# Attention over a paged cache in float32: scores of every second head from rounded parts, and the order of work around them

### What does this kernel compute?

```python
def reference(x, pages, lengths, condition, Wq, Wk, Wv, Wo, q_norm_w, k_norm_w, k_cache, v_cache, weights):
    # x: 32 sequences x 32 tokens x 512; 32 query heads of 128, 8 key heads; 16 pages of 32 cached keys per sequence
    q = rope(rmsnorm((x @ Wq.T).reshape(32, 32, 32, 128), q_norm_w), pos)
    k = rope(rmsnorm((x @ Wk.T).reshape(32, 32, 8, 128), k_norm_w), pos)
    v = (x @ Wv.T).reshape(32, 32, 8, 128)
    k_all = concatenate([k_cache[pages].reshape(32, 512, 8, 128), k], axis=1)     # 544 keys
    v_all = concatenate([v_cache[pages].reshape(32, 512, 8, 128), v], axis=1)
    scores = einsum('bqhd,bkhd->bhqk', q, repeat(k_all, 4, axis=2)) / sqrt(128)
    scores = where(valid, scores, -1e30)          # cached keys at or past the sequence's length are masked
    o = einsum('bhqk,bkhd->bqhd', softmax(scores), repeat(v_all, 4, axis=2)).reshape(32, 32, 4096)
    x = x + o @ Wo.T
    return x + einsum('bct,bcd->bdt', x, weights[condition])
```

### What does the change do?

Heads with an odd number (every second unit, "rounded") get their scores from three matmuls of rounded parts, in two halves of 272 keys: six matmuls in place of two. The parts are new work: GpSimd casts the unit's keys to `k_hi`, VectorE subtracts for `k_lo`; ScalarE rounds two heads of queries at once to `q_hi` four units ahead, VectorE subtracts for `q_lo`. Even heads are computed as before. On GpSimd a step now runs the normalisation of u-5 first, then the key cast of u, then the value gather of a unit further back by one; the transposes and the value product on TensorE lag by 4 and 5 units (3 and 4 before), the reciprocal by 4 (3 before). `prob` has 8 slots in place of 4. SyncE reloads a key buffer after the batch's last low part and the scores of its last even head, where it waited for the scores of its last head. The diff, cut to its core:

```diff
+EVERY = 2
...
@@ -586,14 +587,18 @@
     s = Scope(nc)
     sb, sem = s.sb, s.sem
     with s.ctx:
-        NS = 4
+        NS, NPN = 8, 4
...
+        k_hi = sb("k_hi", [P, 2, KEYS], F32R)
+        k_lo = sb("k_lo", [P, 2, KEYS], F32R)
+        q_hi = sb("q_hi", [P, 2, GROUP // EVERY, P], F32R)
+        q_lo = sb("q_lo", [P, 2, GROUP // EVERY, P], F32R)
...
         prob = sb("prob", [P, NS, KEYS])
-        pn = sb("pn", [P, NS, KEYS])
+        pn = sb("pn", [P, NPN, KEYS])
...
@@ -642,9 +648,13 @@
 
             return u.per(TRIP, plus)
 
+        def splits(u, plus=0):
+
+            return u.per(EVERY, plus)
+
+        def rounded(u):
+
+            return u.slot(EVERY) == EVERY - 1
 
         def places(h):
 
@@ -653,9 +663,31 @@
         FIRST = (NPG + 1) // 2
         AT = 512 - FIRST * PSIZE
 
-        def scores(i):
-
-            return SP_[i].rearrange("p a c -> p (a c)")[:, AT:AT + KEYS]
+        def scores(u):
+
+            if rounded(u):
+                return SP_[u.slot(2)][:, :, 0:HALF]
+            return SP_[u.slot(2)].rearrange("p a c -> p (a c)")[:, AT:AT + KEYS].rearrange("p (a c) -> p a c", a=2)
+
+        def halves(ap):
+
+            return ap.rearrange("p (a c) -> p a c", a=2)
+
+        def part_slot(u):
+
+            return (u.j // EVERY) % 2
+
+        def head_keys(par, h):
+
+            return k_raw[:, par, places(h), h * PSIZE:(h + 1) * PSIZE]
+
+        def split_out(buf, u):
+
+            return buf[:, part_slot(u), :].rearrange("p (n c) -> p n c", c=PSIZE)
+
+        def group_queries(par, h):
+
+            return q_raw[:, par, h * P:(h + GROUP) * P].rearrange("p (e c) -> p e c", c=P)[:, EVERY - 1:GROUP:EVERY, :]
 
         block = s.ctx.enter_context(nc.Block())
 
@@ -684,7 +716,10 @@
...
-                    wait(sp, s_done, before(1))
+                    wait(sp, qlo_done, before(GROUP))
+                    wait(sp, klo_done, before(EVERY))
+                    if EVERY > 1:
+                        wait(sp, s_done, before(1) - 1)
                     load_fresh(nc, sh, kq_f, par, b)
                     load_pages(par, page)
                     wait(sp, fpv_done, before(GROUP))
@@ -698,17 +733,30 @@
             def step(u):
                 if u.within(UNITS):
                     par, h = (u.j // HK) % 2, u.j % HK
-                    if h == 0:
+                    if rounded(u):
+                        wait(pe, klo_done, splits(u, 1))
+                    elif h == 0:
                         wait(pe, k_in[par], trips(u) * (16 * PLACES))
-                        wait(pe, q_in[par], trips(u) * 16)
+                    if u.slot(GROUP) == 0:
+                        wait(pe, qlo_done, groups(u, 1))
                     wait(pe, max_done, u.n(-1))
-                    first, cols = places(h).start, slice(h * PSIZE, (h + 1) * PSIZE)
-                    out = scores(u.slot(2))
-                    for at, many in ((0, FIRST), (FIRST, NPG - FIRST)):
-                        mm = nc.tensor.matmul(out[:, at * PSIZE:(at + many) * PSIZE], q_raw[:, par, h * P:(h + 1) * P],
-                                              k_raw[:, par, first + at:first + at + many, cols], start=True, stop=True)
+                    if rounded(u):
+                        qh, ql = (t[:, groups_slot(u), u.slot(GROUP) // EVERY, :] for t in (q_hi, q_lo))
+                        for half in range(2):
+                            ks = slice(half * HALF, (half + 1) * HALF)
+                            kh, kl = k_hi[:, part_slot(u), ks], k_lo[:, part_slot(u), ks]
+                            out = SP_[u.slot(2)][:, half, 0:HALF]
+                            nc.tensor.matmul(out, qh, kh, start=True, stop=False)
+                            nc.tensor.matmul(out, qh, kl, start=False, stop=False)
+                            mm = nc.tensor.matmul(out, ql, kh, start=False, stop=True)
+                    else:
+                        first, cols = places(h).start, slice(h * PSIZE, (h + 1) * PSIZE)
+                        out = SP_[u.slot(2)].rearrange("p a c -> p (a c)")[:, AT:AT + KEYS]
+                        for at, many in ((0, FIRST), (FIRST, NPG - FIRST)):
+                            mm = nc.tensor.matmul(out[:, at * PSIZE:(at + many) * PSIZE], q_raw[:, par, h * P:(h + 1) * P],
+                                                  k_raw[:, par, first + at:first + at + many, cols], start=True, stop=True)
                     mm.then_inc(s_done, 1)
-                v = u.back(3)
+                v = u.back(4)
                 if v.within(UNITS):
                     wait(pe, pn_done, v.n(1))
                     if v.slot(2) == 1:
@@ -716,14 +764,14 @@
                     wait(pe, pt_evac, v.n())
                     at = v.slot(2) * S
                     for c in range(4):
-                        tr = nc.tensor.transpose(TPa[:, c * P:(c + 1) * P], pn[:, v.slot(NS), at + c * P:at + (c + 1) * P], ident[:, :])
+                        tr = nc.tensor.transpose(TPa[:, c * P:(c + 1) * P], pn[:, v.slot(NPN), at + c * P:at + (c + 1) * P], ident[:, :])
                     tr.then_inc(pt_done, 1)
                     if v.slot(2) == 1:
 
-                        at = (v.slot(NS) - 1) * KEYS + CACHED
+                        at = (v.slot(NPN) - 1) * KEYS + CACHED
                         both = pn[:, :, :].rearrange("p u c -> p (u c)")[:, at:at + 2 * S]
                         nc.tensor.transpose(TPf[0:2 * S, 0:P], both, ident[:, :]).then_inc(ft_done, 1)
-                w = u.back(4)
+                w = u.back(5)
                 if w.within(UNITS):
                     par, h = (w.j // HK) % 2, w.j % HK
                     hd = slice(h * D, (h + 1) * D)
@@ -745,10 +793,20 @@
                         nc.tensor.matmul(bank, v_fresh[:, par, h // GROUP, :], pT_fresh[:, groups_slot(w), :],
                                          start=False, stop=True, skip_group_check=True).then_inc(fpv_done, 1)
 
-            run(pe, step, 4)
+            run(pe, step, 5)
 
         @block.scalar
         def _(act):
+            def round_queries(g):
+
+                par, h = (g.j // HK) % 2, g.j % HK
+                if h == 0:
+                    wait(act, q_in[par], trips(g) * 16)
+                wait(act, s_done, g.n(-GROUP))
+                nc.scalar.copy(q_hi[:, groups_slot(g), :, :], group_queries(par, h)).then_inc(qhi_done, 1)
+
+            round_queries(Unit(0, 0))
+
             def step(u):
                 v = u.back(3)
                 if v.within(UNITS):
@@ -769,6 +827,9 @@
                     nc.scalar.activation(prob[:, u.slot(NS), :], prob[:, u.slot(NS), :], ACT.Exp,
                                          bias=nbias[:, u.slot(NS):u.slot(NS) + 1], scale=q_scale[:, bass.ds(u.n(), 1)],
                                          accum_out=total[:, u.slot(NS):u.slot(NS) + 1]).then_inc(exp_done, 1)
+                g = u.back(-GROUP)
+                if g.slot(GROUP) == 0 and g.within(UNITS):
+                    round_queries(g)
                 w = u.back(4)
                 if w.within(UNITS) and w.slot(GROUP) == GROUP - 1:
                     par, h = (w.j // HK) % 2, w.j % HK
@@ -787,14 +848,26 @@
                     else:
                         nc.scalar.copy(o_out[:, par, (GROUP - KEPT) * P:], bank).then_inc(o_evac, 1)
 
-            run(act, step, 4)
+            run(act, step, 4, straight_end=True)
 
         @block.gpsimd
         def _(pool):
             nc.gpsimd.memset(pT_fresh[:, :, :], 0.0).then_inc(fresh_zero, 1)
 
             def step(u):
-                x = u.back(GATHER_LAG)
+                v = u.back(5)
+                if v.within(UNITS):
+
+                    spent = [(ft_done, pairs(v, -1))] if v.slot(2) == 0 else []
+                    waits(pool, pool_passed, [(rec_done, v.n(1)), (pt_done, v.n(-3))] + spent)
+                    nc.gpsimd.tensor_scalar(pn[:, v.slot(NPN), :], prob[:, v.slot(NS), :], rtotal[:, v.slot(NS):v.slot(NS) + 1], 1.0,
+                                            ALU.mult, ALU.mult).then_inc(pn_done, 1)
+                if u.within(UNITS) and rounded(u):
+                    par, h = (u.j // HK) % 2, u.j % HK
+                    landed = [(k_in[par], trips(u) * (16 * PLACES))] if h == EVERY - 1 else []
+                    waits(pool, pool_passed, landed + [(s_done, u.n(-2 * EVERY + 1))])
+                    nc.gpsimd.tensor_scalar(split_out(k_hi, u), head_keys(par, h), 1.0, 1.0, ALU.mult, ALU.mult).then_inc(khi_done, 1)
+                x = u.back(GATHER_LAG + 1)
                 if x.within(UNITS - HK) and x.j % HK in (0,) + GATHER_AT:
                     h, par = x.j % HK, (x.j // HK + 1) % 2
                     b = batch(x) + 1
@@ -805,15 +878,8 @@
                     else:
                         waits(pool, pool_passed, [(sh.row_set, b + 1), (pv_done, x.n(-h))])
                         gather_values(nc, sh, v_c, par, (GATHER_AT.index(h),))
-                v = u.back(4)
-                if v.within(UNITS):
-
```

(38 more changed lines are left out.)

### What did one profiled run look like?

The page is one execution under the profiler, slowest core; times in us unless marked ns, Lnnn a source line. Parts: engine busy times, 40 slices in busy tenths (PEclk is TensorE's granted clock), DMA queues, the critical chain, the costliest instruction groups (busy, mean ns, idle before and its releaser), DMA issues. The chain is left out here.

```text
span 1168.9 us, 25261 instructions
## 1 busy us (share of the span) xinstructions
PE 1138.0 (97%) x6608; PEld 958.7 (82%) x6608; DVE 631.3 (54%) x1635; ACT 652.7 (56%) x1433; POOL 576.2 (49%) x663
## 2 busy tenths in 40 slices
PE   7988999999979999999999999999999999999998
PEld 5866788888858888888888888888888887888885
DVE  6299998888853343434444444344443444554555
ACT  4344555555557777777777777777777774000000
POOL 0178899889945555545555555545555551000000
PEclk9999999999989999999999999999999999999999
DMA  6555333442268888787879788887879763463421
GB/s 236 203 175 171 109 118 117 148 130 82 90 201 282 267 285 278 266 279 261 289 249 305 251 282 269 272 280 264 283 261 299 247 221 100 135 188 113 135 80 72
DMA packets 202167, 242.36 MB, mean 207 GB/s; under 512 B 18835, under 2 KB 166803, under 8 KB 200724
## 3 DMA queue, kind: packets, MB, share of 16 engines
q1 hardware_dynamic: 182162, 174.70, 46.9%
q0 software_dynamic: 18432, 67.12, 16.8%
q10 hardware_dynamic: 1538, 0.13, 0.1%
HBM read 202.04 MB, written 39.85 MB: 207 GB/s over the span
## 5 line engine op out<-in xcount | busy, mean ns | idle before, releaser
L861 DVE CUSTOM_DVE_ANT_0 prob<-scores,mask 128x544 f32<-128x544 f32 x256 | 185.5, 725 | 362.1 <-PE scores L708 356.6
L813 POOL TENSOR_SCALAR pn<-prob,rtotal 128x544 f32<-128x544 f32 x256 | 190.9, 746 | 232.1 <-DVE rtotal L869 201.1
L708 PE MATMUL scores<-k_raw,q_raw 128*128 128x288 f32 (+1 forms) x1024 | 279.9, 397 | 4.7 <-DVE top_s L861 2.6
L738 PE MATMUL outT<-pT,v_raw 128*128 128x128 f32 x2048 | 270.3, 275 | 0.0
L738 PEld LDWEIGHTS outT<-pT,v_raw 128*128 128x128 f32 x2048 | 248.8, 192 | 0.0
L769 ACT ACTIVATE prob<-prob,nbias,q_scale 128x544 f32<-128x544 f32 x256 | 215.3, 841 | 48.3 <-DVE nbias L873 44.4
L708 PEld LDWEIGHTS scores<-k_raw,q_raw 128*128 128x128 f32 x1024 | 181.8, 193 | 63.0 <-issue 32.1
L757 ACT COPY pT<-probsT 128x512 f32<-128x512 f32 x256 | 150.2, 587 | 113.8 <-PE probsT L719 103.4
L177 POOL DMA_INDIRECT v_raw<-in_v_c,row_now x128 | 140.3, 1096 | 38.4 <-issue 25.5
L477 POOL TENSOR_TENSOR o_raw<-o_raw,v_raw 128x256 f32<-128x256 f32 x160 | 142.3, 909 | 27.4 <-ACT o_raw L436 26.9
L719 PE MATMUL probsT<-ident,pn 128*128 128x128 f32 x1024 | 153.9, 273 | 0.0
(11 more groups left out here) (98 smaller groups left out, 1412.6 us busy)
## 6 DMA issues: line engine op xcount, KB each, us to landing
k_raw<-in_kT SPq DMA_DIRECT2D x512, 128.0 KB
kq_fresh<-o_raw SPq DMA_DIRECT2D x80, 256.0 KB, 2.3
q_raw<-kq_fresh SPq DMA_DIRECT2D x32, 512.0 KB, 4.5
heads_out<-o_out SPq DMA_DIRECT2D x32, 384.0 KB
o_raw<-heads_out SPq DMA_DIRECT2D x6, 2048.0 KB, 9.5
wo_raw<-in_w_all SPq DMA_DIRECT2D x11, 1024.0 KB, 5.5
k_raw<-kq_fresh SPq DMA_DIRECT2D x64, 128.0 KB
wo_raw<-in_woT SPq DMA_DIRECT2D x8, 1024.0 KB, 11.6
```

Of the source, the lines that this page charges most:

```text
L708: mm = nc.tensor.matmul(out[:, at * PSIZE:(at + many) * PSIZE], q_raw[:, par, h * P:(h + 1) * P], k_raw[:, par, first + at:first + at + ma ...
L738: mm = nc.tensor.matmul(out, v_raw[:, par, c, hd], pT[:, w.slot(2), c * P:(c + 1) * P], start=(c == 0 and w.slot(GROUP) == 0), stop=False, ...
L813: nc.gpsimd.tensor_scalar(pn[:, v.slot(NS), :], prob[:, v.slot(NS), :], rtotal[:, v.slot(NS):v.slot(NS) + 1], 1.0, ALU.mult, ALU.mult).the ...
L861: nc.vector.tensor_tensor_reduce(prob[:, p4, :], scores(v.slot(2)), mask[:, places(h).start * S:places(h).start * S + KEYS], 1.0, -3e38, A ...
```

### What were the times without the change?

| | |
|---|---|
| median of 3 executions | 1171.23 us (1170.93 to 1172.62) |
| profiled execution: its own time, its span | 1171.02 us, 1168.9 us |
| granted TensorE clock, mean | 0.996 of full speed |
| busy over the span: TensorE, its weight loads | 1138.0 us (97%), 958.7 us (82%) |
| busy over the span: VectorE, ScalarE, GpSimd | 631.3 us (54%), 652.7 us (56%), 576.2 us (49%) |
| from 600 to 900 us, inside the attention: TensorE | 300.00 us |
| from 600 to 900 us: VectorE, ScalarE, GpSimd | 122.22, 224.95, 157.41 us |
| from 600 to 900 us: DMA share, rate | 0.83, 273 GB/s |
| VectorE, mask and maximum of a unit (L861), x256 | 725 ns each |
| ScalarE, exponential of a unit (L769), x256 | 841 ns each |
| GpSimd, normalisation of a unit (L813), x256 | 746 ns each |
| value gathers between 600 and 900 us: issue to landing, min/median/max | 4.1/5.4/8.0 us |
| VectorE, low part of 512 columns in the projection (L554) | 736 ns each |

### What happened to the run time?

Change in run time: +2.6%.

| | before | after |
|---|---|---|
| median | 1171.28 us | 1202.24 us (1200.49 to 1203.91) |
| ratio, 95% interval | | 1.0262 [1.0241, 1.0283] |
| profiled span | 1168.9 us | 1202.3 us |

A forecast was written before the change was run, and what follows sets the result against it. The prediction took TensorE to bound the attention. From 1171.2 us it took 17.5 us for the rounded matmuls and added 3 us (start 2, short waits 1), giving 1156.7, stated as 1157 us, range 1151 to 1174.

The forecast's parts named there:

- TensorE bounds the attention: Attention, 600 to 900 us: TensorE busy all 300 us, ScalarE 225 us, so only changes to TensorE's step or waits count.
- Six rounded matmuls in place of two plain ones save 0.14 us a unit, 17.5 us: Odd heads' scores on TensorE: 0.77 us for six matmuls instead of 0.91 us, in 128 units.
- The casts and low parts lie off the path: GpSimd key cast 0.75 us, VectorE low part 0.8 us, ScalarE query cast 0.4 us: all three engines have room.
- the attention's start: Longer pipeline and first casts at the start of the attention: a cost of about 2 us, estimated as one step.
- The last gather is issued 4.9 us ahead of its product and lands in about 4.1 us, so that the waits sum to 1 us: Last value gather, behind a normalisation and cast on GpSimd: still lands in time, with 1 us in all for short waits.
- The 4.9 us: Time left for the last value gather once it comes behind a normalisation and a cast on GpSimd: about 4.9 us.
- The 4.1 us: Expected landing time of the last value gather, near the shortest gather in the table, 4.1 us.
- The early key release helps the gather: Key load starts a unit earlier, so the last value gather should land near 4.1 us instead of 7.9 us.
- The rival that was named in the forecast: Gather takes 6 us or more, TensorE waits over 1 us in 31 batches, about 1185 us; slower overall had chance 0.16.

### Why the time went up where a gain was forecast

A time of 1157 us was forecast, between 1151 and 1174 us, and the kernel took 1202.2 us where it had taken 1171.3 us. The main cause, shown: the change moves the last of the four value gathers of each batch to a later place on GpSimd, and TensorE waits for it at the first value product of the next batch. With the gathers placed early (one unit earlier, and the four in four units running) and all else of the change kept the kernel took 1156.6 us. The late gather costs 45.6 us, and it hides a gain of about 15 us.

Step by step:

- **TensorE bounds the attention: right.** It was busy for 300 of 300 us between 600 and 900 us before, and for 299.5 us once the gathers were early. A cost elsewhere counts only where TensorE waits for it.
- **Six rounded matmuls in place of two plain ones save 0.14 us a unit, 17.5 us: right, a little small.** The trace after has the matmuls of 272 columns 0.127 us apart (0.13 was forecast), so a unit's scores take 0.76 us instead of 0.91 us. With the plain scores put back and the parts still made the kernel took 1176.4 us against 1156.6 us: 19.8 us.
- **The casts and low parts lie off the path: right where TensorE needs the parts, wrong for the gather.** The kernel with early gathers that makes all parts but keeps plain scores was 4.4 us slower than the kernel before, at the attention's start (2 us was forecast). After the start TensorE did not wait for a part. But the parts stand on the way to the last gather: the key cast is ahead of it on GpSimd, and the two subtractions on VectorE delay it, as the next point shows.
- **The last gather is issued 4.9 us ahead of its product and lands in about 4.1 us, so that the waits sum to 1 us: this step failed, on both numbers.** In the 31 batches of the changed kernel it was issued 4.1 us (median) ahead of the time at which its product could have started, and the product started 5.6 us (median) after the issue. In one batch these times were 721.90, 726.00 and 726.90 us.
  - The 4.9 us: the gather had been issued 8.3 us ahead of its product, 1.5 us in front of a normalisation, and now stands behind this normalisation and a key cast (720.39 to 721.90 us, 1.5 us). But the normalisation itself also came closer to its product, 5.6 us ahead of it where it was 6.8 us. About 0.8 us of that stands on VectorE: the mask and maximum ahead of the reciprocal that this normalisation needs started 1.0 us after its scores ended, 0.2 us before the change, because the subtraction of the query parts stood in front. This is read from the timeline; no run tested it by itself, and the other 0.4 us was not followed up.
  - The 4.1 us: this is the shortest of the 60 gathers, and not that of a last gather. The gather's issue alone takes 1.56 us in all 31 batches instead of 1.10 us, as it falls beside the subtraction of the key parts.
  - A loss of 0.9 us in this batch, 1.47 us on average, times 31 is 45.6 us where 1 us was forecast.
  - The Trainium skill, in "DMA: Bandwidth & Descriptors", section "Anatomy of one DMA — SWDGE (gpsimd) path", puts such a transfer at a fixed 2.0 us or so and its bytes at 436 GB/s, which gives an estimate of 3.2 us for the 524 KB of a gather (67.12 MB in 128); the 4.1 to 8.0 us of the trace before stand against it, and they decide.
- **The early key release helps the gather: right in direction, too small to save it.** With the release put back the kernel took 1216.7 us, 14.4 us more than the changed kernel. In the changed kernel SyncE had issued the last of the next batch's keys 1.9 us ahead of the gather (median); in the kernel before it went on until 5.2 us after it, and that gather landed 7.2 us after its issue. Most of this distance comes from the gather's later place, not from the release: with the release put back it is still 1.1 us ahead.

The rival that was named in the forecast, a gather that lands late and costs over 1 us in each of 31 batches, was the right one; it was put at 1185 us and came out at 1202 us, as the loss in a batch was 1.47 us. Its condition, a gather that takes 6 us or more, was met in only one batch of 31: with 4.1 us of slack 5.6 us were enough. How thin the slack already was could be read in the kernel before: the gather landed 0.35 us ahead of its product in one batch. Moving the gathers of that kernel one unit later, with nothing else changed, cost 64 us (1235.0 us).

The parts thus weigh: rounded products about -20 us, new places on GpSimd about +46 us, a slower start about +4 us, which makes +30 us where +31 us was measured. The early key release is no further term, as the +46 us were measured with it in place; without it they are some 14 us more. With the gathers issued one unit earlier the changed kernel took 1173.6 us, and with them put ahead of the normalisation and the cast within the step 1173.5 us, and no less, as TensorE still waited for the gather in 20 batches; both runs had been expected at 1155 to 1165 us. In both the last gather was issued 7.1 us ahead, with its issue back at 1.10 us, but its product started about 7.5 us after it (medians). The slower issue is thus not what was left. The gather again ran beside the load of the keys, which SyncE went on issuing until 2.3 us after the gather's issue; how long a gather takes with no key load beside it was not tried.

### What carries over to other kernels?

When a pipeline gets a step longer, list every prefetch that is issued from the same queues and work out, for the tightest one, its issue and its deadline as times, with the whole queue ahead of it in order; 0.35 us of slack before does not survive a move of a unit. A change that puts work ahead of a DMA issue on the same engine, or on an engine that this work waits for, is a change of that DMA's start, even when the engines are half idle. Take a transfer's landing from those issues that stand under the same load, not from the shortest. And issuing a transfer earlier need not land it earlier by as much: here 3.0 us of an earlier issue gave about 1 us of an earlier landing, while the gather ran beside more of the key load.

### What did the runs show of the hardware that was not expected?

A value gather's issue on GpSimd takes longer when VectorE's subtraction for `k_lo` runs beside it. In the changed kernel, GpSimd and VectorE together:

```profile
714.19 1.10 POOL L178 DMA_INDIRECT v_raw<-in_v_c,row_now  x1 [0.16 <-issue]
...
721.77 0.72 DVE L928 TENSOR_TENSOR k_lo<-k_raw,k_hi 128x544 fp32r<-128x544 f32 x1 [1.47 <-POOL k_hi L869]
721.90 1.56 POOL L178 DMA_INDIRECT v_raw<-in_v_c,row_now  x1 [0.17 <-issue]
722.41 0.72 DVE L939 CUSTOM_DVE_ANT_0 prob<-scores,mask 128x544 f32<-128x544 f32 x1
```

Without the subtraction the issue took 1.10 us, beside it 1.56 us, while the subtraction kept its 0.72 us. All 31 gathers of the changed kernel that were issued while the subtraction for `k_lo` ran took 1.56 us, and the 91 of the run with the gathers one unit earlier took 1.57 us in the median. The shorter subtraction for `q_lo` shows that the time grows with what the subtraction still has to run: with 0.24 to 0.30 us left the issue took 1.23 us, with 0.36 to 0.42 us left 1.35 us (medians of the changed kernel), with 0.59 us left 1.56 us. Which of the two starts first counts too. In the run with the gathers one unit earlier, six issues began 0.038 to 0.045 us after the start of that subtraction and took 1.10 us; six others began 0.047 to 0.058 us after it and took 1.34 us. In the kernel before, where no such subtraction exists in the attention, all 60 gathers between 600 and 900 us took 1.08 to 1.10 us. The Trainium skill, in "SBUF — State Buffer", section "SBUF: two separate sides", says that a VectorE operation with two SBUF inputs and a GpSimd operation that reads SBUF exclude each other from a shared port for a whole instruction. The trace fits a wait of that kind: the issue took 0.46 us more, and the subtraction still had 0.59 us to run when it began. That this port is the cause was not tested by itself.
